# One 128x32 product per head of x1's token sums, split into four products with 32-column stationary blocks

**Profile.** How to read it: one execution, slowest core, us unless ns; L and a number is a source line. 1 busy time by engine, 2 the same in 40 slices (tenths; PEclk the granted TensorE clock), 3 DMA queues, 4 the chain that set the end, 5 groups by cost and what they waited for, 6 DMA issues and landing times.

```text
span 2421.1 us, 33310 instructions
## 1 busy us (share of the span) xinstructions
PE 2370.7 (98%) x11584; PEld 1974.4 (82%) x11584; DVE 1635.2 (68%) x2721; ACT 1148.8 (47%) x1921; POOL 501.6 (21%) x516
## 2 busy tenths in 40 slices
PE   7889999999999999999999999999999999999997
PEld 5778888888888888888888888888888888888786
DVE  7867586675857758586685866758577585865543
ACT  5344454445444545455445454454445454544543
POOL 3231212122111311112111121221113111121200
PEclk9989999999999999999999999999999999999999
DMA  8153446354454534546344463544546345443341
GB/s 296 61 157 126 154 148 201 103 182 124 141 192 122 192 113 140 174 123 200 114 145 160 139 201 106 177 128 142 189 122 195 110 140 174 124 155 96 105 126 66
DMA packets 96552, 354.66 MB, mean 146 GB/s; under 512 B 11906, under 2 KB 11906, under 8 KB 86146
## 3 DMA queue, kind: packets, MB, share of 16 engines
q1 hardware_dynamic: 79490, 318.97, 37.6%
q0 software_dynamic: 16896, 33.56, 8.4%
HBM read 329.42 MB, written 23.07 MB: 146 GB/s over the span
## 4 chain that ended last, share of the span: by engine, by line
PE 93%; DVE 2%; ACT 1%; issue 1%; POOL 0%; ACTq 0%; DVEq 0%; POOLq 0%
PE acc L1138 28%; PE h_ps L1122 10%; PE h_ps L1124 9%; PE h_ps L1123 9%; PE m L979 6%; PE m L981 6%; PE m L980 6%; PE m L1019 2%; PE m L1020 2%; PE m L1021 2%; PE m L1035 2%; PE m L1094 2%; PE m L992 2%; PE m L1108 1%; PE m L1005 1%
## 5 line engine op out<-in xcount | busy, mean ns | idle before, releaser
L514 ACT ACTIVATE hid<-h_ps,b 128x512 f32<-128x512 f32 x256 | 176.4, 689 | 627.4 <-PE h_ps L1124 626.6
L1138 PE MATMUL acc<-we_hi,h_hi 128*128 128x512 f32 x1024 | 407.0, 397 | 1.6 <-DVE h_lo L853 1.6
L1122 PE MATMUL h_ps<-x2T_hi,we_hi 128*128 128x512 f32 x1024 | 406.2, 397 | 1.3 <-DVE x2T_lo L839 1.3
L853 DVE TENSOR_TENSOR h_lo<-hid,h_hi 128x512 fp32r<-128x512 f32 x256 | 214.1, 837 | 274.5 <-ACT h_hi L519 274.5
L1124 PE MATMUL h_ps<-x2T_hi,we_lo 128*128 128x512 f32 x1024 | 399.3, 390 | 0.0
L1138 PE MATMUL acc<-we_hi,h_lo 128*128 128x512 f32 x1024 | 399.1, 390 | 0.0
L1138 PE MATMUL acc<-we_lo,h_hi 128*128 128x512 f32 x1024 | 399.0, 390 | 0.0
L1123 PE MATMUL h_ps<-x2T_lo,we_hi 128*128 128x512 f32 x1024 | 398.7, 389 | 0.0
L845 DVE TENSOR_TENSOR we_lo<-raw,we_hi 128x1024 fp32r<-128x1024 f32 x256 | 319.7, 1249 | 29.5 <-ACT we_hi L504 29.5
L457 ACT ACTIVATE e_f<-m,sb_qkv,scale 128x512 f32<-128x512 f32 x120 | 93.5, 779 | 483.4 <-PE m L981 477.7
L979 PE MATMUL m<-xT_hi,wq 128*128 128x512 f32 x684 | 268.3, 392 | 8.5 <-DVE wq L632 8.2
(11 more groups left out here) (206 smaller groups left out, 3667.7 us busy)
## 6 DMA issues: line engine op xcount, KB each, us to landing
raw<-in_w SPq DMA_DIRECT2D x256, 512.0 KB, 4.1
wq<-wq_scratch SPq DMA_DIRECT2D x168, 512.0 KB, 3.3
x<-in_x_tok SPq DMA_DIRECT2D x16, 1024.0 KB, 5.5
x<-in_b_proj POOLq DMA_DIRECT2D x16, 1024.0 KB, 15.1
ctx_T<-in_ctxT SPq DMA_DIRECT2D x16, 1024.0 KB, 8.5
ctx_tok<-in_ctx_tok SPq DMA_DIRECT2D x16, 1024.0 KB, 4.8
x<-in_b POOLq DMA_DIRECT2D x16, 1024.0 KB, 11.6
out_dram<-x SPq DMA_DIRECT2D x16, 1024.0 KB, 4.8
```

Source lines behind the costliest of these rows:

```text
L514: act.activation(hid[:, f % 2, :], H_PS[:, :], ACT.Relu, bias=b1[:, b % 2, f:f + 1]).then_inc(h_done, 1)
L853: dve.tensor_tensor(h_lo[:, f % 2, :], hid[:, f % 2, :], h_hi[:, f % 2, :].bitcast(F32), ALU.subtract).then_inc(hlo_done, 1)
L1122: pe.matmul(H_PS[:, :], we_hi[:, g % NW, js], x2T_hi[:, j, :], start=(j == 0), stop=False)
L1138: last = pe.matmul(acc[t][:, :], hx[:, f % 2, ts], wx[:, g % NW, C:], start=(f == 0 and n == 0), stop=(f == FC - 1 and n == 2))
```

**Old kernel.**

- time, median of 3 runs: 2421.51 us (2420.52 to 2422.11)
- profiled execution, own time: 2422.74 us
- profiled span: 2421.1 us, 33310 instructions
- granted TensorE clock: 0.992 of full speed
- TensorE matmul (PE) busy: 2370.7 us, 98%
- TensorE weight load (PEld) busy: 1974.4 us, 82%
- VectorE busy: 1635.2 us, 68%
- ScalarE busy: 1148.8 us, 47%
- GpSimd busy: 501.6 us, 21%
- share of the chain that ended last: PE 93%, VectorE 2%, ScalarE 1%, issue 1%

**Computes.**

```python
x = _layernorm(x + _L0_attn_ref(...))            # x1
x = _layernorm(x + _L0_xattn_ref(x, ctx, ctx))   # x2
x = _layernorm(x + _L0_ffn_ref(x, ...))

def _channel_attention(qm, km, vm, scale):       # 4 heads of 128 channels, twice (global, local)
    qh, kh, vh = ...                             # b h d n: channels by tokens
    attn = softmax(einsum('bhdn,bhen->bhde', qh, kh) * scale, axis=-1)
    return einsum('bhde,bhen->bhdn', attn, vh)
att_global = _channel_attention(q * wqg + bqg, k * wkg + bkg, v * wvg + bvg, scale)
```

**Change tried.** Each product of `x_sums`, 128 stationary columns against 32 moving ones, is replaced by four, of 32 stationary columns each (SEG is 32). Each reads its quarter of the head's block and writes its own 32 partitions of the same PSUM columns. The values and their places are the same. `means` is left as it was.

```diff
                 for h in range(XH):
-                    last = pe.matmul(col_ps[:, h, :], x_sum[:, h * P:h * P + P], ones[:, 0:SUM], start=True, stop=True)
+                    for k in range(0, P, SEG):
+                        last = pe.matmul(col_ps[k:k + SEG, h, :], x_sum[:, h * P + k:h * P + k + SEG], ones[:, 0:SUM],
+                                         start=True, stop=True)
                 last.then_inc(sx_mm, 1)
```

**Forecast.** The prediction took TensorE to bound the kernel, with matmuls busy for 98% of the span. Dearer pairs and switches, 16 x (0.47 + 0.2) = 10.7 us, gave 2432 us, range 2425 to 2445, slower by 0.4%.

**After the run.** New time over old: 0.9983, so close to no change.

The changed kernel takes 2417.58 us (median of 20 runs, 2414.09 to 2419.1) against 2421.06 us for the kernel before: a ratio of 0.9983, with a 95% interval of 0.9977 to 0.999. It is faster by 3.5 us, 0.17%, where 10.7 us more had been forecast.

What follows compares the result with a forecast made beforehand.

Steps and rivals of the forecast that it cites:

- That TensorE's time counts in full: Token sums of x1 lie on TensorE's chain between large products that wait for nothing; gains or losses count in full, sixteen times.
- ScalarE's copy or GpSimd's reuse of the tile: Behind the sums: both come later by under a microsecond, and nothing large waits for them.
- The price of a pair: In the changed token sums: 40 ns for each of 32 pairs, 1.28 us against 0.81, +0.47 us per call.
- two narrow neighbours: Existing narrow products taken to bound the new pairs' pace: 32 pairs in 2.39 us, 75 ns each; 8 in 0.28 us, 35 ns.
- The rival: In the token sums: products to different partitions overlap, 20 ns a pair, +0.03 us per call, 2422 us; within 0.2% given 13%.
- The switches into and out of narrow blocks: Around each call of the token sums: going to narrow blocks and back costs together +0.2 us per call.
- the late entry: At each call's start: the first narrow load is not pulled ahead, so the first matmul starts about 0.1 us late.
- the exit: Behind each call: a large product after narrow blocks takes 0.43 us, where after the present sums 0.31, +0.12 us.

**Why the time fell where the forecast said it would rise.**

**The main cause.** Products that go to different sets of partitions one after the other overlap on TensorE. "Sets" are the four groups of 32 output partitions, and a pair is one load and one matmul, two of which make an fp32 product. The 32 pairs of a call take 0.39 us, 12 ns each, where eight pairs with full 128-column blocks took 0.81 us, 101 ns each; so the kernel went from 2421.1 to 2417.6 us. The very same 32 pairs, issued so that eight in a row go to one set, take 0.83 us and the kernel 2424.0 us, against 2418.0 for the changed kernel beside it. So neither the small blocks nor their number bring the gain, but that neighbours in the instruction stream go to different sets.

**That TensorE's time counts in full: right.** The forecast took the sums to lie on the chain between large products that wait for nothing. Each call brings the large products behind it forward by 0.33 us (0.30 us at the call looked at), 15 times over, and nothing shrinks the lead between the calls. One loss elsewhere, in the clock near the end of the span, is told with the sum. Nor did ScalarE's copy or GpSimd's reuse of the tile bring a new wait.

**The price of a pair: wrong, and the step that failed.** The forecast put a pair with 32 stationary and 32 moving columns at 40 ns, between two narrow neighbours: 75 ns with 32 stationary and 128 moving columns, and 35 ns with 1 stationary and 8 moving ones, taken as a floor. Measured: 12 ns. That turns 32 x 40 = 1.28 us per call into 0.39, 14.2 us over sixteen calls, as much as the whole error (10.7 us forecast more, 3.5 us measured less). Neither row was a bound. Both neighbours send eight pairs in a row to one set of partitions, and their products accumulate there. Giving the 75 ns neighbour its sets in turn brought it to 32 ns, with the same shapes, and took 18 us off the kernel. And even for pairs in one set 40 ns was too much; the run set by set had 26.

**The rival was the right mechanism, still under-sized.** The forecast named overlap of different sets as the strongest way to no slowdown, at 20 ns a pair and 2422 us, and left it out of the sum without giving a reason. None of the narrow products whose times it used takes the sets in turn. The diff shows just that order: the inner loop steps through the partitions. A time within 0.2% of before, as it came out, had been given a chance of 13%, and more time 84%.

The Trainium skill, "TensorE: Matmul & The Clock Gate", Part 3 (Packing small matmuls), states that tiles at different positions of the array hold weights of their own and that their work overlaps. By that rule, the trace agrees: 0.39 us with the sets in turn against 0.83 us set by set.

The Trainium skill, "TensorEngine Tiling (Array Packing)", Instruction Overhead, gives each matmul an overhead of about 60 cycles; that would be 25 ns at 2.4 GHz, and by it, as an estimate, 0.8 us for a call of 32. The trace comes near it set by set, at 26 ns a matmul, and disagrees where the sets take turns, at 12 ns; the measurement decides.

**The switches into and out of narrow blocks: right in kind, too large by two thirds.** The forecast had 0.2 us per call. By starts it is 0.12 us: the first narrow product comes 0.09 us late, and the second large one behind costs 0.03 us more. The run set by set confirms it: 0.83 us of pairs, 0.02 more than before, and 0.11 us more per call in all. The forecast had counted one delay twice. It took 0.1 us for the late entry from the starts, and 0.12 us for the exit from the chain, whose pieces begin at modelled ends (1059.68 is the modelled end of a product that started at 1059.29, for 0.39 us), so that the late entry shows up in the piece of the exit.

The Trainium skill, "TensorEngine Tiling (Array Packing)", Key Properties, states that changing the tiling mode drains the engine. The trace agrees in kind, and 0.12 us for in and out is what it costs here.

**The sum.** 15 calls x 0.33 = 4.9 us gained behind the opening (the first 156 us). Near 2284 us of the span 1.5 us go back: the granted clock falls to 1.2 GHz for 3.4 us after TensorE has waited 1.39 us for GpSimd's sum ahead of the last token sums of x2, and the starts of large products stand 0.43 us apart instead of 0.23. The forecast had no term for the clock. Five profiles of altered kernels show that stretch, one of them with the old token sums of x1, and three of the kernel before don't, after the same wait. So it doesn't need narrow blocks in these sums, and the time at which the wait falls doesn't decide either; what does stays open. What is left is 3.4 us; the medians say 3.5. That they agree to 0.1 us is partly luck, since the opening alone moves single executions by 2 us.

**Two sets instead of four** give about half: 64-column blocks take 37 ns a pair and 0.59 us per call. After the switches, which cost about the same as for four, that leaves 0.13 us per call, 1.9 us behind the opening. Of these 1.5 us go back at the lower clock, and the kernel took 2420.9 us, not to be told from the kernel before.

**What to carry to other kernels.**

When small products are paced by the load of their stationary block, split the block over sets of partitions and let neighbouring products go to different sets; then ask first in which order the sets come, since the same products set by set gained nothing (2424.0 us). Where narrow products exist already, look at the order of their loops before their shapes: the exchange of two loops in the denominator was worth 18 us, five times the change studied here. Then look at the waits that such a gain uncovers: there TensorE came to wait 0.66 us for ScalarE at one call. A row can bound the price of a new operation only if it also has its order: both narrow rows at hand were of products that go to one set in a row.

**What the runs showed of the hardware.**

- A narrow pair (32 stationary and 32 moving columns, fp32) costs 12 ns with four sets in turn and 26 ns in runs of eight to one set. With 128 moving columns it is 32 ns in turn and 75 ns in runs of eight, which there also accumulate in one place.
- Columns loaded per time: 128-column blocks 0.79 ns a column (101 / 128), 32-column blocks in one set 0.81 (26 / 32), two sets of 64 in turn 0.58 (37 / 64), four of 32 in turn 0.38 (12.2 / 32). Both records of an fp32 product go to one set, so even in turn every second pair follows one to its own set; whether that limits the 12 ns was not tried.
- Between 128-column blocks and narrow ones TensorE loses 0.12 us for in and out, about the same for blocks of 64 and of 32 columns.
- After the same wait of 1.39 us the clock fell in five profiles and stayed up in three; what decides is open. 3.4 us at the lower level cost 1.5 us, as much as nearly five calls had gained.
